# Moving the short of a sum and a guess's cube in a recurrent scan, and eight adds on TensorE

**Profiler page.** One profiled execution on the slowest core, in us unless ns is written; L12 is line 12 of the kernel. 1 busy time (PEld: TensorE's weight loads), 2 busy tenths in 40 slices (PEclk: granted clock), 3 DMA queues, 4 the chain that ended last, 5 costly groups with the idle time before them and its releaser, 6 DMA issues.

```text
span 588.2 us, 34452 instructions
## 1 busy us (share of the span) xinstructions
PE 540.8 (92%) x13399; PEld 488.5 (83%) x13399; DVE 530.1 (90%) x3825; ACT 421.5 (72%) x2782; POOL 119.6 (20%) x450
## 2 busy tenths in 40 slices
PE   3999999999999999999999999999999999998997
PEld 2888888888888888888888888888888886887897
DVE  7999999999999999999999999999999987756775
ACT  3777777777777777777777777777777774356553
POOL 8211121113212321232123212321111113000000
PEclk9999999999999999999999999999999999989999
DMA  5000000000000111100000000000000000000002
GB/s 169 22 22 22 22 22 23 22 22 22 23 22 22 41 40 40 40 4 4 4 4 6 4 3 5 4 4 4 6 4 4 4 4 1 0 1 2 1 1 71
DMA packets 6531, 10.95 MB, mean 19 GB/s; under 512 B 1744, under 2 KB 3040, under 8 KB 6368
## 3 DMA queue, kind: packets, MB, share of 16 engines
q1 hardware_dynamic: 6368, 8.76, 4.9%
HBM read 7.70 MB, written 1.05 MB: 15 GB/s over the span
## 4 chain that ended last, share of the span: by engine, by line
DVE 79%; PE 16%; issue 3%; ACT 1%; DMA 0%; DVEq 0%
DVE cubes L802 12%; DVE th_lo L794 10%; DVE p_sum L789 8%; DVE cube_hi L797 6%; DVE guess L789 5%; DVE r_q L789 5%; DVE p L813 4%; DVE psum L847 4%; DVE p_lo L789 4%; DVE p_guess L789 4%; DVE trace L813 3%; DVE poly L844 3%; DVE curve L834 2%; PE psum L1356 2%; PE psum L1358 2%
## 5 line engine op out<-in xcount | busy, mean ns | idle before, releaser
L1101 PE MATMUL psum<-hi,c_lo 128*128 128x8 f16 x2048 | 156.0, 171 | 2.5 <-DVE c_lo L784 2.5
L1101 PE MATMUL psum<-hi,c_hi 128*128 128x8 f16 x2048 | 155.8, 171 | 0.0
L1101 PE MATMUL psum<-th_lo,c_hi 128*128 128x8 f16 x2048 | 133.6, 173 | 0.5 <-issue 0.4
L1101 PEld LDWEIGHTS psum<-hi,c_lo 128*128 128x128 f16 x2048 | 125.7, 106 | 2.6 <-DVE c_lo L784 2.6
L1105 PE MATMUL psum<-resid,km 128*128 128x16 f16 x1024 | 109.0, 183 | 20.2 <-DVE p_lo L789 2.1
L1105 PE MATMUL psum<-q,km 128*128 128x16 f16 x768 | 111.5, 190 | 12.4 <-DVE q_lo L789 0.5
L1101 PEld LDWEIGHTS psum<-hi,c_hi 128*128 128x128 f16 x2048 | 121.6, 104 | 0.0
L536 ACT ACTIVATE psum<-psum 128x16 f32<-128x16 f32 x512 | 85.9, 168 | 48.1 <-PE psum L1105 35.1
L1105 PE MATMUL psum<-p_hi,km 128*128 128x16 f16 x896 | 113.2, 182 | 0.0
L1105 PE MATMUL psum<-p_lo,km 128*128 128x16 f16 x896 | 113.1, 182 | 0.0
L1101 PEld LDWEIGHTS psum<-th_lo,c_hi 128*128 128x128 f16 x2048 | 94.8, 106 | 12.9 <-issue 0.4
(11 more groups left out here) (210 smaller groups left out, 1728.7 us busy)
## 6 DMA issues: line engine op xcount, KB each, us to landing
w_ffn<-in_w_gate_up_t SPq DMA_DIRECT2D x8, 256.0 KB, 2.7
w_ffn<-in_w_down_t SPq DMA_DIRECT2D x4, 256.0 KB, 2.9
xt<-in_x_tok SPq DMA_DIRECT2D x4, 256.0 KB, 3.0
hm<-in_cond_row SPq DMA_DIRECT2D x4, 256.0 KB, 4.1
out_y<-xt SPq DMA_DIRECT2D x8, 128.0 KB, 1.7
qtok<-in_x_feat SPq DMA_DIRECT2D x1, 896.0 KB, 4.9
ct<-in_coupling_t SPq DMA_DIRECT2D x1, 256.0 KB, 2.8
wqt<-in_wq_t SPq DMA_DIRECT2D x1, 256.0 KB, 5.1
```

The source lines that it names most:

```text
L1101: return mm(state[s][:, m * B:(m + 1) * B], part[:, k, m * P:(m + 1) * P], moving[:, k * B:(k + 1) * B], start=start, stop=stop)
```

**Timings so far.**

- time, median of 3 runs: 592.25 us
- the profiled execution's own time: 590.03 us
- its span in the profile: 588.2 us
- TensorE (PE) busy: 540.8 us (92%)
- VectorE (DVE) busy: 530.1 us (90%)
- ScalarE (ACT) busy: 421.5 us (72%)
- GpSimd (POOL) busy: 119.6 us (20%)
- chain that ended last, by engine: DVE 79%, PE 16%, issue 3%, ACT 1%
- mean granted TensorE clock: 0.997

**Reference program.**

```python
def _derivative(q, p, drive, coupling, bias):
    i_couple = jnp.tanh(q) @ coupling.T
    dq = q - q ** 3 / 3.0 - p + drive + i_couple + bias
    dp = EPSILON * (q + ALPHA - BETA * p)
    return (dq, dp)

def _rk4_step(q, p, drive, coupling, bias):
    dq1, dp1 = _derivative(q, p, drive, coupling, bias)
    dq2, dp2 = _derivative(q + 0.5 * DT * dq1, p + 0.5 * DT * dp1, drive, coupling, bias)
    dq3, dp3 = _derivative(q + 0.5 * DT * dq2, p + 0.5 * DT * dp2, drive, coupling, bias)
    dq4, dp4 = _derivative(q + DT * dq3, p + DT * dp3, drive, coupling, bias)
    q_next = q + DT / 6.0 * (dq1 + 2 * dq2 + 2 * dq3 + dq4)
    p_next = p + DT / 6.0 * (dp1 + 2 * dp2 + 2 * dp3 + dp4)
    return (jnp.clip(q_next, -CLAMP, CLAMP), jnp.clip(p_next, -CLAMP, CLAMP))
...
x = x + attention(recurrence(cond_2048, cond_2048, x, coupling, bias), ...)
x = x + ffn(attention2(x, cond_2048, ...), w_gate_up, w_down)
```

**Change tried.** The high part of the sum q2 + 2 q3 is taken from 3 q2 in the second stage, where it was taken from the sum itself in the third; the low part is still the sum less that high part. The square of the guess for the fourth stage goes behind the third stage's tanh and square on ScalarE, and the high part of its cube behind the third stage's scan on VectorE. The low part of the sum goes ahead of `p_guess`. TensorE puts eight adds to the fourth bank behind the close of the third bank and the fourth's first products, where they stood ahead of the third bank's last products. One semaphore goes.

```diff
@@ ScalarE
                 tanh(1, q_act)
                 squared(1, q_act)
+                act.wait_ge(q2_ready, now)
+                nc.scalar.activation(both_hi[:, :], q2, ACT.Copy, scale=3.0 / SHORT_UNIT)
                 act.wait_ge(r2_ready, now)
                 short(1, r2_q[:, :])
-                act.wait_ge(guess41_ready, now)
-                guess_squared(1, guess41[:, :])
 
                 act.wait_ge(coupled[1], now)
                 tanh(2, state[1])
                 squared(2, state[1])
+                act.wait_ge(guess41_ready, now)
+                guess_squared(1, guess41[:, :])
                 nc.scalar.activation(hi41[:, :], guess41[:, :], ACT.Tanh, scale=down_third).then_inc(hi41_ready, 1)
                 less_cube(1, now)
-                act.wait_ge(q_both_ready, now)
-                nc.scalar.activation(both_hi[:, :], q_both[:, :], ACT.Copy, scale=1.0 / SHORT_UNIT).then_inc(both_hi_ready, 1)
@@ VectorE
                 axpy(p_sum2[:, :], q2, NEXT_Q[1], p_sum1[:, :]).then_inc(booked[0], 1)
+
+                low_tanh(2, hi23, now)
+                cube_low(2, factor2, now)
                 dve.wait_ge(guess_square_ready, 2 * now)
                 cube_high(1, guess41[:, :])
-
-                low_tanh(2, hi23, now)
-                cube_low(2, factor2, now)
                 axpy(q_both[:, :], state[1], 2.0, q2).then_inc(q_both_ready, 1)
                 dve.wait_ge(booked[0], 2 * now)
                 axpy(r3_q[:, :], r2_q[:, :], -BACK, state[1]).then_inc(r3_ready, 1)
                 axpy(p_sum3[:, :], state[1], NEXT_Q[2], p_sum2[:, :]).then_inc(booked[1], 1)
+                dve.wait_ge(q_both_ready, now)
+                axpy(both_lo[:, :], q_both[:, :], 1.0 / SHORT_UNIT, both_hi[:, :], ALU.subtract).then_inc(both_lo_ready, 1)
                 if now < T:
                     dve.wait_ge(booked[1], now)
                     axpy(p_guess[:, :], guess41[:, :], NEXT_Q[3] / 3.0, p_sum3[:, :]).then_inc(p_guess_ready, 1)
-                dve.wait_ge(both_hi_ready, now)
-                axpy(both_lo[:, :], q_both[:, :], 1.0 / SHORT_UNIT, both_hi[:, :], ALU.subtract).then_inc(both_lo_ready, 1)
@@ TensorE
                 add(2, HALF_OF, q_lo[:, :])
                 add(2, HALF_OF, q_16[:, 0, :])
+                pe.wait_ge(lo_ready[2], now)
+                low_products(2, c_hi, th_lo[:, 0, :])
+                pe.wait_ge(cube_lo_ready[1], now)
+                add(2, MINUS, cube_low_of(1), True).then_inc(coupled[2], 1)
+
+                pe.wait_ge(hi41_ready, now + 1)
+                high_products(3, hi41, start=False)
+                low_products(3, c2_hi, th_lo[:, 0, :])
+                add(3, MINUS_TWICE, cube_low_of(1))
                 slope(3, now, PLUS_THRICE, MINUS_THRICE)
                 add(3, P_BACK3, p_high_now)
                 add(3, P_BACK3, p_low_now)
                 add(3, MINUS_TWICE, cube_hi[:, 0, :])
                 add(3, Q_TWICE, q_16[:, 1, :])
-                pe.wait_ge(lo_ready[2], now)
-                low_products(2, c_hi, th_lo[:, 0, :])
-                pe.wait_ge(cube_lo_ready[1], now)
-                add(2, MINUS, cube_low_of(1), True).then_inc(coupled[2], 1)
-
-                pe.wait_ge(hi41_ready, now + 1)
-                high_products(3, hi41, start=False)
-                low_products(3, c2_hi, th_lo[:, 0, :])
-                add(3, MINUS_TWICE, cube_low_of(1))
                 pe.wait_ge(cube_hi_ready[1], now)
                 add(3, MINUS, cube_hi[:, 1, :])
```

More of the change, by code:

```diff
@@ L289, in fhn_attention_ffn @@
         q_both_ready = sem("q_both_ready")
-        both_hi_ready = sem("both_hi_ready")
         both_lo_ready = sem("both_lo_ready")
@@ L1172, in _ @@
                 add(2, HALF_OF, q_16[:, 0, :])
[L1173 to L1177, removed]
                 pe.wait_ge(lo_ready[2], now)
@@ L1186, in _ @@
                 add(3, MINUS_TWICE, cube_low_of(1))
+                slope(3, now, PLUS_THRICE, MINUS_THRICE)
+                add(3, P_BACK3, p_high_now)
+                add(3, P_BACK3, p_low_now)
+                add(3, MINUS_TWICE, cube_hi[:, 0, :])
+                add(3, Q_TWICE, q_16[:, 1, :])
                 pe.wait_ge(cube_hi_ready[1], now)
```

**Forecast.** The prediction took each step's chain of waits, not a full engine, as the bound over 128 steps: 0.01 us per step gained, 1.3 us in all, giving 591.0 us, range 587.0 to 595.0.

**Outcome.** About level: a run takes 0.46% less time than it did.

The changed kernel takes 589.12 us (median of 20 runs, 585.95 to 591.76), the kernel before 592.18 us (median of 20). The ratio is 0.9954, with a 95% interval of 0.9938 to 0.9971: about 2.7 us faster by the ratio, 3.1 us by the medians. The profiled execution of the changed kernel took 591.33 us and had a lower granted TensorE clock (mean 0.986) than that of the kernel before (0.997), so its span of 589.5 us is longer than 588.2 us although the median is shorter. The two profiles have to be compared by stretches.

The account below looks back on a forecast made before the run.

Parts of the forecast that it names:

- Faster, 591.0 us, in a range of 587.0 to 595.0: Whole kernel: predicted 591.0 us, range 587.0 to 595.0; chances faster 0.45, same 0.30, slower 0.25.
- the 0.01 us that was counted on: Recurrent scan, each of 128 steps: about 0.01 us gained in the likeliest case, 1.3 us in all.
- The square delays the third tanh by at most 0.02 us: Third stage, ScalarE: putting the guess's square behind the tanh starts the tanh at most 0.02 us earlier, an estimate.
- Nothing for VectorE's order: VectorE, third and fourth stages: no gain counted for the guess cube's move; it now lies between the two scans.
- The eight adds give nothing by themselves, and hide in TensorE's idle time: TensorE: no gain in the third stage; in the fourth, about 0.23 us of adds against 0.18 us idle, expected to hide.
- The feared 0.05 us: Fourth stage, TensorE: by the cadence of seven loads, the queue with the moved adds could come 0.05 us late.
- The fourth scan keeps its place: Fourth stage, VectorE: scan expected unmoved, as the guess cube comes before it but the wait for the sum's high part goes.
- The strongest other side, 598.6 us,: Every step's closing add pushed 0.05 us late by the moved adds, 6.4 us in all, with no third-stage gain: 598.6 us.

**Why the prediction came out as it did.**

The main cause of the gain: two instructions that make the guess for the fourth stage, its square on ScalarE and its cube on VectorE, stood ahead of the true third stage in the queues, and now stand behind it. The loop of 127 steps went from 469.2 to 465.0 us. With the square alone put back the stage up to the third tanh is as long as before (0.891 us, changed 0.871) and the loop takes 468.1 us, so the square's place is worth 3.1 of the 4.2 us; with square and cube put back the loop takes 468.9 us, and the kernel 590.53 us. Taking the high part of q2 + 2 q3 early, from 3 q2, is a condition of the gain: with it taken from the sum again the loop takes 469.9 us.

- **Faster, 591.0 us, in a range of 587.0 to 595.0.** The median is 589.12 us, inside the range, and the direction was right, at a stated chance of 0.45, less than even. The loop's gain, 0.033 us a step, is about three times the 0.01 us that was counted on; the range of 4 us either way held the time in spite of that.
- **The square delays the third tanh by at most 0.02 us.** Right, at the full size: the time from the end of the second stage's scan to the third tanh went from 0.321 to 0.300 us. ScalarE worked through its queue in order: wherever the square is ahead, the tanh starts 0.12 to 0.20 us behind the square's start (mean 0.14). The Trainium skill, "TensorE: Matmul & The Clock Gate", section "Architectural detail: the array is 16× 32×32, not 1× 128×128", says that ScalarE and VectorE are strict FIFO; the trace agrees. The sum then took only half of the 0.02 us, and that term was too small.
- **Nothing for VectorE's order.** This step failed: the prediction asked only whether the cube in its new place would delay the fourth scan, and gave the cube's leaving its old place, right ahead of the third stage's subtraction, no price. The time from the tanh to that subtraction went from 0.226 to 0.200 us, and with square and cube put back it is 0.226 again; with the square alone put back it stays at 0.200. Of these 0.026 us the scan's start gained 0.014 and its end 0.009, as the scan itself took 0.005 us longer. The scan's start probably hangs on ScalarE's square of the state as well: it came 0.043 us behind that square's end before, 0.033 us behind it now, and 0.031 to 0.033 us behind it in the fourth stage of every kernel here. That was not tried. The rest of the third stage's 0.014 us, 0.005, lies between the scan and the next tanh.
- **The eight adds give nothing by themselves, and hide in TensorE's idle time.** Right as far as the runs can tell: with them put back alone the loop takes 465.4 us against 465.0, and the kernel 588.55 us against 589.12. They took 0.21 us and not the 0.23 of the estimate, and the fourth stage stayed at 0.847 us. The feared 0.05 us came of setting the time of eight loads, counted from start to start, against an idle time of 0.18 us that counts from the end of the load ahead; from start to start the room was 0.28 us. So 23.3 us of TensorE's waiting went from the list of waits for a gain of at most 0.4 us. The eight came 0.026 us apart. The Trainium skill, "TensorE: Matmul & The Clock Gate", section "Wait — 56ns, not 53.3ns?", says that small matmuls never start closer than about 25 ns; the trace bears this out, as no two matmuls of the loop start less than 25 ns apart.
- **The fourth scan keeps its place.** Right, 0.300 us behind its tanh before and 0.301 after, but only together with the sum's early high part. With that undone alone the kernel takes 592.38 us and the loop 469.9: on ScalarE the high part then stands behind an instruction that waits 0.20 us for the moved cube, and right in front of the fourth tanh, and costs 0.03 us a step there.
- **The strongest other side, 598.6 us,** needed the adds to close the fourth bank 0.05 us late. The add's load came 0.05 us behind the scan's end in both kernels, on average over all steps.

The range also had to hold the granted clock after the loop, which the prediction did not think of. A run at 0.986 took about 4.4 us more than one at 0.996 or above (591.49 against 587.06 us, means of 3 and 7 runs of the changed kernel). Both kernels spread this way, so it is no cost of the change that these runs show. Between the 3.0 to 3.6 us at a like clock and the 4.2 us of the loop about 1 us is left, from one trace of each kernel; that stays open.

**What to carry to other kernels.**

In a chain where every stage starts with a tanh on an in-order engine, look for what stands right ahead of that tanh and of the instruction that reads it; work that isn't needed until later belongs behind it, even if the engine is idle when that work starts. Moving it can push what waits for it, and what stands behind that in a queue, in front of the next stage's tanh, so look for a link there that can be made from older data, as 3 q2 stood in for q2 + 2 q3. A wait that is long in the list of waits is worth nothing where another input of the same closing instruction comes later.

**What the runs showed of the hardware.**

TensorE's granted clock fell to half (1.2 GHz) some time after the loop in every profiled execution, and not at one place. In the changed kernel it fell some 40 us after the loop, within 515 to 520 us (0.79), while TensorE ran 32 matmuls of 32 columns each (514.99 to 519.23 us). The profile shows the engine busy without a gap there and at 0.50 from 520 to 530 us, 5.00 of 5.00 us; the ends of matmuls are modelled, so such a row does not show how full the engine was. With the square alone, the adds alone or the sum's high part put back, the clock fell some 60 us after the loop, behind a wait of 1.3 us for ScalarE. The mean granted clock differs from run to run of the same kernel, 0.986 to 0.997 over 20 runs of the changed one, and the lowest and highest of these lie 4.4 us apart in time, more than this change is worth. What sets it off was not tried.
